# Both attentions of a fused transformer kernel: an earlier place for the first unit's shift rows and exponentials

### Which function is being tuned?

```python
x = L0_attn_queries                                     # (2, 1024, 128), float32
x = x + 0.5 * ffn0(layernorm(x))                        # 8 experts, top-k routing
x = x + attn0(layernorm(x), keys, values)               # 16 heads of 8, 512 keys, no mask
x = x + 0.5 * ffn0(layernorm(x))
x = x + 0.5 * ffn1(layernorm(x))                        # 8 experts, top 2
x = x + attn1(layernorm(x))                             # 16 heads of 8, causal, 1024 keys
x = x + 0.5 * ffn1(layernorm(x))
# in both attentions: softmax(q k / sqrt(8)) v
```

### What does the change do?

The transpose of the first unit's shift rows is placed ahead of the fifth maximum (n == 4) of the second unit in both attentions; it was ahead of the seventh in the first attention and of the tenth in the second. The first unit's exponentials begin seven ring entries from that transpose on, so six maxima behind it; it was 8 entries in the first attention and 17 in the second. All later units keep their places.

```diff
+AHEAD_FIRST = 7
...
         for n, item in enumerate(items):
-            if n == (9 if causal else 6) and u >= 1:
+            if u >= 1 and n == (4 if u == 1 else 9 if causal else 6):
                 at.append(len(ring))
                 ring.append(("T", u - 1))
...
-    ahead = [min(n + (AHEAD_L1 if causal else AHEAD_L0), len(ring)) for n in at] + [len(ring)]
+    ahead = [min(n + (AHEAD_FIRST if u == 0 else AHEAD_L1 if causal else AHEAD_L0), len(ring)) for u, n in enumerate(at)]
+    ahead.append(len(ring))
```

### Where does the old version spend its time?

The page is one execution under the profiler, slowest core; times in us unless marked ns, Lnnn a source line. Parts: engine busy times, 40 slices in busy tenths (PEclk is TensorE's granted clock), DMA queues, the critical chain, the costliest instruction groups (busy, mean ns, idle before and its releaser), DMA issues.

```text
span 808.9 us, 12070 instructions
## 1 busy us (share of the span) xinstructions
PE 700.0 (87%) x4043; PEld 296.9 (37%) x4043; DVE 620.7 (77%) x1626; ACT 409.5 (51%) x819; POOL 82.7 (10%) x230
## 2 busy tenths in 40 slices
PE   5885999999999768979472999999999999985895
PEld 4432232233222134444141544434344344433542
DVE  7774978998989455779975978988789875517798
ACT  4732278788878714220051156367777777771100
POOL 1004112111211000000002113400000000000000
PEclk9895599999999958969876579789999999997799
DMA  4023022200000000000004531343100000000001
GB/s 135 21 64 93 24 75 66 73 28 15 15 14 10 14 7 0 1 12 1 0 1 116 129 77 47 89 106 77 34 8 9 8 8 9 9 21 7 0 1 52
DMA packets 17344, 29.93 MB, mean 37 GB/s; under 512 B 5097, under 2 KB 13561, under 8 KB 16121
## 3 DMA queue, kind: packets, MB, share of 16 engines
q1 hardware_dynamic: 17186, 29.03, 14.1%
q10 hardware_dynamic: 96, 0.13, 0.1%
HBM read 18.25 MB, written 6.16 MB: 30 GB/s over the span
## 4 chain that ended last, share of the span: by engine, by line
PE 63%; DVE 22%; issue 6%; ACT 3%; DMA 3%; SPq 1%; POOL 1%; ACTq 0%; DVEq 0%; POOLq 0%
PE PS L930 16%; PE PS L880 16%; PE PS L913 15%; DVE X L1274 7%; PE PS L883 2%; ACT PR L1028 2%; DVE st L1107 2%; PE PS L803 2%; PE PS L751 1%; DVE XN L1117 1%; PE PS L916 1%; SPq L329 1%; PE PS L603 1%; PE PS L625 1%; DVE X L1246 1%
## 5 line engine op out<-in xcount | busy, mean ns | idle before, releaser
L1375 DVE TENSOR_REDUCE MX<-PS 128x1 f32<-128x512 f32 (+3 forms) x560 | 343.0, 668 | 87.5 <-PE PS L883 45.1
L1028 ACT ACTIVATE PR<-PS 128x512 f32<-128x512 f32 (+3 forms) x640 | 302.8, 538 | 120.2 <-PE PS L916 70.6
L880 PE MATMUL PS<-KSB,QSA 72*128 72x512 bf16 (+3 forms) x640 | 226.6, 382 | 15.8 <-issue 7.6
L913 PE MATMUL PS<-QSA,KSB 75*128 75x512 bf16 (+3 forms) x640 | 219.0, 360 | 6.7 <-ACT PR L1028 4.6
L930 PE MATMUL PS<-PR,V 128*16 128x512 f32 (+3 forms) x1280 | 154.0, 550 | 2.1 <-ACT PR L1028 1.7
L913 PEld LDWEIGHTS PS<-QSA,KSB 75*128 75x128 bf16 x640 | 62.1, 99 | 179.1 <-ACT PR L1028 125.6
L880 PEld LDWEIGHTS PS<-KSB,QSA 72*128 72x128 bf16 x640 | 66.2, 104 | 75.6 <-DVE MX L1375 23.2
L1274 DVE SCALAR_TENSOR_TENSOR X<-PS,SEL,X 128x128 f32<-128x128 f32 x256 | 71.3, 344 | 3.3 <-PE PS L751 1.4
L751 PE MATMUL PS<-We,XD 128*128 128x512 f32 x128 | 66.0, 649 | 4.1 <-DVE X L1274 4.1
L957 ACT ACTIVATE XD<-PS 128x512 f32<-128x512 f32 x24 | 17.7, 765 | 99.0 <-PE PS L597 96.6
L883 PE MATMUL PS<-maskb,identb 128*128 128x128 bf16 x256 | 55.6, 242 | 0.0
(11 more groups left out here) (188 smaller groups left out, 596.0 us busy)
## 6 DMA issues: line engine op xcount, KB each, us to landing
QSA<-scr_q SPq DMA_DIRECT2D x18, 384.0 KB
KSB<-scr_k SPq DMA_DIRECT2D x12, 384.0 KB
XD<-OG SPq DMA_DIRECT2D x124, 32.0 KB
scr_q<-XD SPq DMA_DIRECT2D x24, 128.0 KB, 2.4
QSA<-scr_q SPq DMA_DIRECT2D x12, 192.0 KB
scr_k<-XN SPq DMA_DIRECT2D x12, 128.0 KB, 2.4
KSB<-scr_k SPq DMA_DIRECT2D x6, 192.0 KB
X<-in_L_attn_queries SPq DMA_DIRECT2D x2, 512.0 KB, 4.0
```

What stands on the lines that cost most here:

```text
L880: mm = pe.matmul(dst[:, o:o + w], QS[0:SHIFT_ROW, 2 * b + c, 4 * g + i, s0:s0 + P], KSof(b, t0)[0:SHIFT_ROW, 4 * g + i, tl:tl + w], start= ...
L913: mm = pe.matmul(score_bank(n)[:, 0:CH - off], KSof(b, tt * P)[0:ROWS, 4 * g + i, tl:tl + P], QS[0:ROWS, 2 * b + c, 4 * g + i, off:CH], st ...
L1028: act.activation(PR[:, n % NSLOT, off:CH], score_bank(n)[:, 0:CH - off], ACT.Exp)\
L1375: dve.tensor_reduce(MX[:, u % 2, t0 // CH, st, i0:i0 + nh], bank(m % 4)[:, 0:nh * w].rearrange("p (i t) -> p i t", i=nh), AX, ALU.max)\
```

### What were the times without the change?

| | before |
|---|---|
| median of 3 runs (lowest to highest) | 812.47 us (810.02 to 815.27) |
| profiled execution, its own time | 810.65 us |
| its span | 808.9 us |
| TensorE busy | 700.0 us (87%) |
| VectorE busy | 620.7 us (77%) |
| ScalarE busy | 409.5 us (51%) |
| mean granted clock of TensorE | 0.88 |

### What was expected?

TensorE at 1.2 GHz was taken as the limit at each attention's head, VectorE close behind. Terms +0.7 − 0.5 − 1.2, with a little less waiting downstream, gave about −2 us: 810.5 us, range 805.0 to 815.0.

### What happened to the run time?

About level: a run takes 0.40% more time than it did.

| | before | after |
|---|---|---|
| median of 20 runs (lowest to highest) | 812.37 us (809.49 to 820.78) | 816.13 us (811.42 to 822.11) |
| ratio after to before, 95% interval | | 1.0040 (1.0022 to 1.0059) |
| profiled execution, its own time (span) | 810.65 us (808.9 us) | 814.74 us (813.0 us) |
| TensorE busy | 700.0 us | 700.4 us |
| VectorE busy | 620.7 us | 620.7 us |

The kernel became slower by 0.4%, about 3.3 us by the ratio (the two medians lie 3.8 us apart). The work is the same on every engine; waiting and the clock have changed.

A forecast was written before the change was run, and what follows sets the result against it.

The forecast's parts named there:

- a term for a clock that rises earlier: Second attention's head: the rise to 2.4 GHz comes 4.7 us forward, −2.3 us, weighed about a half, −1.2 in the sum.
- a little less waiting downstream in the second attention: Second attention, behind its head: slightly less waiting, given no size of its own in the sum of about −2 us.
- The rival named: Both transposes stall VectorE, clock not earlier, second unit's maxima late, next exponentials wait: +2 us, 814.5 us; no separate chance.
- First attention, head: First attention's start: transpose can't run sooner, VectorE loses 0.6 us, scores 0.6 us sooner with three maxima owed: net +0.7 us.
- The scores were forecast 4.7 us sooner: Second attention's head: first scores near 457.5 instead of 462.2 us, maxima and statistics pushed behind; the move alone saves 0.5 us.

### Why was the prediction wrong?

The prediction was 810.5 us, some 2 us faster, with 805 to 815; measured were 816.13 us, slower by 0.4%.

**The main cause is a fall of TensorE's clock far from the place that was edited.** At the end of the first attention TensorE waits 1.6 us for the maxima of the last unit, which GpSimd splits before they are transposed. The change moves the time at which this wait comes, and behind it the granted clock fell from 2.4 to 1.2 GHz in all three traces with the first attention's change, the wait unfilled and no matmuls added, so that the last unit there takes 18.1 to 20.8 us. At full clock it takes 17.05 us; in the trace of the kernel before it took 17.90 us, as the clock fell at the unit's very end, at 283.2 us. With the first attention changed alone the kernel was slower by a ratio of 1.0033 (1.0015 to 1.0052); with the same change and the wait filled with eight matmuls without use the clock stayed and the ratio was 0.9986 (0.9967 to 1.0004), 811.32 us against 811.49 us for the kernel before with its wait filled in the same way. Both attentions changed with the wait filled wasn't run, and how often the clock falls in executions without a trace isn't known.

**Why the same wait brings the clock down in one kernel and not in the other: when it comes.** In every trace with this wait unfilled it was 1.6 us long. From the rise of the clock at the head of the attention (taken at the end of the window of 0.1 us that holds it, so up to 0.1 us short) to the end of the wait:

| kernel | us after the rise | clock behind the wait |
|---|---|---|
| before | 165.1 | stays |
| second attention changed alone | 165.1 | stays |
| transposes moved alone | 165.6 | stays |
| first attention changed alone | 165.9 | falls |
| both changed, second trace | 166.0 | falls |
| both changed, first trace | 166.5 | falls |
| before, five matmuls added in the middle | 166.7 | falls |
| first attention changed, eight matmuls added | 167.6 | stays |

The last two rows are the test: the old order moved later falls, and lost 4.4 us for 1.1 us of added work; the new order moved on again stays. In all four traces with a fall, the fall came 167.2 to 167.3 us after the rise, whether the wait had ended 0.5 or 1.3 us before it. So in these eight traces the time of the wait parts the falls from the others; why it does, no run shows. The Trainium skill, "TensorE: Matmul & The Clock Gate", Part 1, says that the monitor behind the clock runs freely and doesn't start with the kernel, so that the place of a change of clock differs between runs of one kernel. The traces agree: in the two traces of the changed kernel the rise came 24.0 and 23.3 us after the first attention's first matmul.

The wait's place after the rise thus has two parts. One is the order of work: counted from the first matmul, the wait ended 189.3 to 189.8 us in with the first attention unchanged (three traces, one with the wait filled) and 189.8 to 190.4 us in with it changed (four traces, one filled). The other is the rise, which came 23.3 to 24.7 us after the first matmul, in no clear order by kernel. Of the 1.5 us between the trace of the kernel before and the first trace after, 0.4 us is the order and 1.1 us the rise. So the change doesn't bring the fall about by itself in an execution: it moves the wait by about half a microsecond, towards the times at which the clock falls.

**The step that failed: the sum had a term for a clock that rises earlier, and none for one that falls.** It weighed the clock at the head alone, where the change acts, with −1.2 us, and took all that lies behind for unchanged because the work is unchanged. The term left at nothing came to 0.2 to 2.9 us in the traces (a last unit of 18.1 to 20.8 us against 17.90 us before), and to 2.5 us in the medians with the first attention changed alone (813.55 against 811.06 us), which is gone with the wait filled. A further 1 us of the forecast gain, a little less waiting downstream in the second attention, rested on no row; there TensorE got a new wait of 1.92 us. The rival named, some 2 us because late maxima hold up the next unit's exponentials, has the wrong place for most of the loss: in the trace after, the second unit's exponentials begin 30.9 us after the first attention's first matmul, as before, and 29.0 us after the second attention's, where before it was 30.8 us.

**First attention, head: right in kind, from a row misread.** The forecast was that the transpose already waited 0.56 us for GpSimd and couldn't run sooner, that the first scores would come 0.6 us sooner and that 0.7 us would be lost. The 0.56 us is idle time of the weight loads; TensorE was busy with maxima up to 90.13 us and began the transpose at 90.22 us, 12.30 us after its first matmul. Placed two maxima earlier it ran 0.4 us sooner (11.89 us after), and TensorE then waited 0.88 us for GpSimd. The scores come 0.8 us sooner (15.39 against 16.20 us after the first matmul). The output copy of the first unit comes 32.65 us after the first matmul against 32.69 us, and 33.2 us with the first attention changed alone: a loss of 0 to 0.5 us. Small as it is, it shifts the last wait.

**Second attention: the earlier scores came, the gain didn't.** The scores were forecast 4.7 us sooner and came 4.66 us sooner (12.28 against 16.94 us after the first matmul). The rise of the clock, given a chance of about a half, came forward too, from 25.6 to 22.1 us after that matmul. But the first unit's output copy is not earlier: 32.6 us against 32.25 us. The second unit's exponentials still begin 1.7 us earlier, the third unit's 0.5 us later (44.8 against 44.4 us). The maxima pushed behind the scores are packed more densely, and TensorE now has to wait for VectorE behind a chain of twelve small operations for a reciprocal square root. VectorE and TensorE of the kernel after, timeline, first and last of that chain and the wait:

```profile
476.09 0.17 DVE L1097 TENSOR_SCALAR RQ<-mvb 128x16 f32<-128x16 f32 x1
...
478.38 0.17 DVE L1103 SCALAR_TENSOR_TENSOR rsb<-RQ 128x16 f32<-128x16 f32 x1
...
478.59 1.16 DVE L1377 TENSOR_REDUCE MX<-PS 128x2 f32<-128x512 f32 x2
```

```profile
476.98 0.38 PE L915 MATMUL PS<-QSA,KSB 75*128 75x512 bf16 x1
...
479.34 0.34 PE L882 MATMUL PS<-KSB,QSA 72*128 72x384 bf16 x1 [1.92 <-DVE MX L1377]
```

Before, the same chain ran from 472.5 to 474.9 us and TensorE had matmuls to do throughout. Behind the wait of 1.92 us the clock was at 1.2 GHz from 480.8 to 487.6 us, 6.8 us, where before it was there from 481.1 to 484.6 us. The same wait stands in the trace with the second attention changed alone (1.93 us). The strongest rival, that this is the main cause, is answered by that run: a ratio of 1.0015 (0.9998 to 1.0032). Whether the second attention adds a loss stays open. So does whether the transposes alone, with the exponentials in their old place, would do it: they measured 1.0027 (1.0003 to 1.0051), with a trace in which the clock stayed.

### What carries over to other kernels?

Look for waits of TensorE at full clock ahead of dense stretches (1.6 us here), also where a change doesn't act: a shift of half a microsecond far ahead can change how often the clock falls behind them. Matmuls without use in such a wait made the kernel's time independent of that shift here. The earlier start gained nothing here, where TensorE was full already and the work packed behind it left a new wait.

### What did the runs show of the hardware that was not expected?

A wait of 1.62 us was enough for the granted clock to fall from 1.00 to 0.50 behind it, or not, with no difference in the wait itself. When it fell, it stayed down for 3.4 us in two traces, for 10.2 us in one and for 13.6 us in one, though TensorE was busy 3.96 to 4.00 us of every 4 us in the last. Added work can cost less than its own time: eight matmuls, 1.9 us busy, in the middle of the changed first attention left its span from first matmul to last output copy at 208.9 us, against 208.5 us with the same change and no added work, and 210.6 and 208.1 us in the two traces with both attentions changed.
